# Causal attention of sixteen heads: four heads side by side on TensorE's column quarters, and the softmax shift as a bias column

## The edit

Four heads now share a unit of work. A unit is one key tile of 128 against 512 queries of four heads, or fewer queries on the diagonal. Heads lie on the two row halves in the scores and on the four column quarters in the products, so each stack of a head is loaded once and not twice, and a block of queries ends with four finished heads side by side: one copy, one turn of four transposes and one division for four heads, with no sum of partial results. The shift is a column of 128 partitions that the exponentials add as their bias; the 49th row, its transfers and the wait for them are gone from this path. The products read 17 columns of the values in place, where before they read 32 of a padded copy. The diagonal units come first in a block, and the other key tiles follow in falling order. The stacks of a group of four heads are loaded by blocks of 512 columns, 24 transfers each; those of the next group start when the scores of a block have been made. The diff, with the branch for unbounded norms left out (a line "..." stands for lines left out, also for removed lines that the listing above shows):

```diff
@@ -393,99 +393,88 @@
 ST = 2
 BUFS = 3
...
+QUAD = P // 32
+NG = H // QUAD
+SLOTS = 4
+SLOT = QUAD * GW
+def group_units():
+    units = []
+    for qb in reversed(range(QB)):
+        units += [(qb, GT * qb + m) for m in range(GT)]
+        units += [(qb, kt) for kt in reversed(range(GT * qb))]
+    return units
+UNITS = [(g,) + u for g in range(NG) for u in group_units()]
+NP = len(UNITS)
+def diag_of(i):
+    _, qb, kt = UNITS[i]
+    return kt - GT * qb if kt >= GT * qb else None
+def width(i):
+    return GW - P * (diag_of(i) or 0)
+def step_list():
+    steps = []
+    for i in range(NP):
+        both = width(i) <= GW // 2
+        steps += [(i, (0, 1, 2, 3))] if both else [(i, (0, 1)), (i, (2, 3))]
+    return steps
+STEPS = step_list()
+NB = len(STEPS)
+LAST_STEP = {i: u for u, (i, _) in enumerate(STEPS)}
+DIAGS = [i for i in range(NP) if diag_of(i) is not None]
+MASK_OF = {i: n for n, i in enumerate(DIAGS)}
+BLOCKS = [(g, qb) for g in range(NG) for qb in reversed(range(QB))]
+BLOCK_OF = [BLOCKS.index(UNITS[i][:2]) for i in range(NP)]
+FIRST_UNIT = {b: min(i for i in range(NP) if BLOCK_OF[i] == b) for b in range(len(BLOCKS))}
+FINAL_UNIT = {b: max(i for i in range(NP) if BLOCK_OF[i] == b) for b in range(len(BLOCKS))}
+def place_of(i, c):
+    return width(i) * (c if width(i) > GW // 2 else (0, 2, 1, 3)[c])
 def bounded_schedule():
...
+    beside, turns, nxt, at = {u: [] for u in range(1, NB + 1)}, [], 0, 0
+    def ready(u):
+        return nxt < NP and (LAST_STEP[nxt] + (diag_of(nxt) is not None) < u or u == NB)
+    for u in range(1, NB + 1):
+        while True:
+            due = turns and (turns[0][0] < u or u == NB or nxt < NP and BLOCK_OF[nxt] == turns[0][1] + 2)
+            late = ready(u) and LAST_STEP[nxt] < u - 3
+            fresh = ready(u) and (u - at > 1 or late or u == NB)
+            small = ready(u) and diag_of(nxt) == GT - 1 and at == u
+            if due and (not ready(u) or BLOCK_OF[nxt] == turns[0][1] + 2 or u == NB):
+                beside[u].append(("T", turns.pop(0)[1]))
+            elif (fresh and at != u) or small or (u == NB and nxt < NP):
+                beside[u].append(("V", nxt))
+                if nxt == FINAL_UNIT[BLOCK_OF[nxt]]:
+                    turns.append((u + 2, BLOCK_OF[nxt]))
+                nxt, at = nxt + 1, u
+            elif u < NB or nxt == NP and not turns:
+                break
     return beside
 BESIDE = bounded_schedule()
...
 LIMIT = 40.0
@@ -504,19 +493,17 @@
         qs = [pool.sb(f"qs{s}", [STACKED, T], F32R) for s in range(NSTK)]
         ks = [pool.sb(f"ks{s}", [STACKED, T], F32R) for s in range(NSTK)]
         one_row = pool.sb("one_row", [2, GW])
-        shift_row = pool.sb("shift_row", [1, GW], F32R)
+        shift_col = pool.sb("shift_col", [P, 1])
         vs = [pool.sb(f"vs{u}", [P, NT, 32]) for u in range(2)]
-        ring = pool.sb("ring", [P, RING * GW])
-        diag = [pool.sb(f"diag{n}", [P, DIAG_W]) for n in range(2)]
+        ring = pool.sb("ring", [P, SLOTS * SLOT])
         pr = [ring[:, 2 * GW * r:2 * GW * (r + 1)].rearrange("p (a q) -> p a q", a=2) for r in range(PR)]
-        none = pool.sb("none", [P, 32])
         longest = pool.sb("longest", [P, 1])
         both = pool.sb("both", [1, 2])
         product = pool.sb("product", [1, 1])
         root = pool.sb("root", [1, 1])
         bounded = pool.sb("bounded", [1, 1], I32)
-        sums = pool.sb("sums", [P, GT, D + 1])
         osb = [pool.sb(f"osb{u}", [P, GW]) for u in range(2)]
+        recips = pool.sb("recips", [P, GT, QUAD])
         mcol = pool.sb("mcol", [P, NT, QB])
         rowmax = pool.sb("rowmax", [P, NT])
         shift = pool.sb("shift", [P, 2, NT], F32R)
@@ -534,22 +521,20 @@
         o_ok, v_in, shift_ok, step, recip_ok = pool.sem("o_ok"), pool.sem("v_in"), pool.sem("shift_ok"), pool.sem("step"), pool.sem("recip_ok")
         longest_ok, lengths_ok, both_ok, product_ok, root_ok, bound_ok = (
             pool.sem(n) for n in ("longest_ok", "lengths_ok", "both_ok", "product_ok", "root_ok", "bound_ok"))
...
+        column_ok, spread_ok, ones_in = (pool.sem(n) for n in ("column_ok", "spread_ok", "ones_in"))
+        block_in = [pool.sem(f"block_in{b}") for b in range(QB)]
+        diag_seen, probs_seen, turned, o_free, zeroed = (
+            pool.sem(n) for n in ("diag_seen", "probs_seen", "turned", "o_free", "zeroed"))
+        STACK = 2 * len(Q_PARTS) * 16
+        BLOCK = 2 * NSTK * len(HALVES) * len(Q_PARTS) * 16
         SHIFT = 2 * 16
         DIAG = 2 * QB
         FIRST = head_plan(False, True)
         PLAN, LAST = head_plan(True, True), head_plan(True, False)
         N_FIRST = len(FIRST)
         N_HEAD = sum(e[0] in "MTF" for e in PLAN)
...
+        CLEARED = 1
+        ONES = NSTK * 16
         CHAIN = 2
         def rolled(eng, body):
@@ -568,179 +553,168 @@
             return N_FIRST + N_HEAD * h
...
+        def slot(i):
+            return ring[:, SLOT * (i % SLOTS):SLOT * (i % SLOTS + 1)]
         def bounded_scalar(act):
...
+            act.wait_ge(column_ok, 1)
+            for step, (i, heads) in enumerate(STEPS):
+                w = width(i) * len(heads) // 2
                 act.wait_ge(psS_ok, step + 1)
...
+                if i >= SLOTS:
+                    act.wait_ge(p_free, i - SLOTS + 1)
+                at = place_of(i, heads[0])
+                dst, src = slot(i)[:, at:at + 2 * w], scores[step % BUFS][:, :, 0:w]
+                if w == GW:
+                    src = src.rearrange("p a q -> p (a q)")
+                else:
+                    dst = dst.rearrange("p (a q) -> p a q", q=w)
+                nc.scalar.activation(dst, src, ACT.Exp, bias=shift_col[:, :]).then_inc(p_ok, 1)
         def bounded_vector(dve):
             v = nc.vector
             tri = k["tri"][:, :]
...
+            def mask(i):
+                dve.wait_ge(p_ok, LAST_STEP[i] + 1)
+                corners = slot(i)[:, 0:QUAD * width(i)].rearrange("p (c q) -> p c q", q=width(i))[:, :, 0:P]
+                v.tensor_tensor(corners, corners, tri.unsqueeze(1).to_broadcast([P, QUAD, P]), ALU.mult).then_inc(masked, 1)
+            def copy(b):
+                dve.wait_ge(p_free, FINAL_UNIT[b] + 1)
+                if b >= 2:
+                    dve.wait_ge(turned, b - 1)
+                v.tensor_copy(osb[b % 2][:, :], psO[b % 2][:, :]).then_inc(o_ok, 1)
+            def divide(b):
+                g, qb = BLOCKS[b]
+                dve.wait_ge(turned, b + 1)
+                sums = psO[b % 2][:, :].rearrange("p (t c d) -> p t c d", t=GT, d=32)
+                v.reciprocal(recips[:, :, :], sums[:, :, :, D]).then_inc(recip_ok, 1)
+                dve.wait_ge(recip_ok, b + 1)
+                v.tensor_tensor(o[:, qb * GT:(qb + 1) * GT, g * QUAD * D:(g + 1) * QUAD * D].rearrange("p t (c d) -> p t c d", d=D),
+                                sums[:, :, :, 0:D], recips[:, :, :].unsqueeze(3).to_broadcast([P, GT, QUAD, D]),
+                                ALU.mult).then_inc(o_free, 1)
+                dve.wait_ge(o_free, b + 1)
+            dve.wait_ge(spread_ok, 1)
+            v.tensor_scalar(shift_col[:, :], psO[1][:, 0:1], -SLACK, None, ALU.mult).then_inc(column_ok, 1)
+            v.memset(psO[0][:, :], 0.0).then_inc(zeroed, 1)
+            dve.wait_ge(column_ok, 1)
+            v.memset(psO[1][:, :], 0.0).then_inc(zeroed, 1)
+            for step in range(NB + 1):
+                if step < NB and LAST_STEP[STEPS[step][0]] == step and STEPS[step][0] in MASK_OF:
+                    mask(STEPS[step][0])
                 for kind, n in BESIDE.get(step, []):
                     if kind == "T":
-                        divide(*divmod(n, QB))
-                    elif n % NP in ENDS:
-                        copy(n)
+                        divide(n)
+                    elif n == FINAL_UNIT[BLOCK_OF[n]]:
+                        copy(BLOCK_OF[n])
         def bounded_tensor(pe):
             t = nc.tensor
...
+            def score(step):
+                i, heads = STEPS[step]
+                g, qb, kt = UNITS[i]
+                fresh = step == 0 or STEPS[step - 1][0] != i
+                if fresh and qb == QB - 1 and (kt == GT * qb or kt % GT == GT - 1 and kt < GT * qb):
+                    pe.wait_ge(block_in[kt // GT], BLOCK * (g + 1))
+                if step >= BUFS:
+                    pe.wait_ge(p_ok, step + 1 - BUFS)
+                q0 = GW - width(i)
+                for c in heads:
+                    half, at = HALVES[c % 2], (c // 2) * width(i) if len(heads) == QUAD else 0
+                    ins = t.matmul(scores[step % BUFS][:, c % 2, at:at + width(i)],
+                                   ks[c // 2][half:half + SROWS, kt * P:(kt + 1) * P],
+                                   qs[c // 2][half:half + SROWS, qb * GW + q0:(qb + 1) * GW], start=True, stop=True,
                                    tile_position=(half, 0))
                 ins.then_inc(psS_ok, 1)
...
+            def values(i):
+                g, qb, kt = UNITS[i]
```

(170 more changed lines are left out.)

12 lines of the change are left out of this document (removed).

## The computation

```python
x = L0_attn_query                                   # 1 x 4096 x 256
qkv = einsum('bte,fe->btf', layernorm(x), in_proj_weight)   # 16 heads, D = 16
q = q / sqrt(D)
scores = einsum('bhqd,bhkd->bhqk', q, k)
scores = where(causal, scores, -inf)
attn = softmax(scores)
out = einsum('bhqk,bhkd->bhqd', attn, v)
x = x + out @ out_proj_weight.T
# then, untouched: experts of layer 0, linear attention and experts of layer 1
```

## The kernel as it stood

| | before |
|---|---|
| time, median of 3 runs | 2654.3 us |
| profiled execution, its time | 2654.72 us |
| its span in the trace | 2652.9 us |
| TensorE busy, share of the span | 2370.1 us, 89% |
| ScalarE busy | 1557.2 us, 59% |
| VectorE busy | 1214.8 us, 46% |
| exponentials of full steps (896) | 864.3 us busy, 80.5 us idle before them |
| exponentials of diagonal steps (256) | 171.0 us busy, 22.9 us idle before them |
| ScalarE busy from 160 to 1210 us | 964.62 of 1050 us |
| granted TensorE clock from 160 to 1210 us | 1.00 |

### Its profile

One profiled execution on the slowest core, in us unless ns is written; L12 is line 12 of the kernel. 1 busy time (PEld: TensorE's weight loads), 2 busy tenths in 40 slices (PEclk: granted clock), 3 DMA queues, 4 the chain that ended last, 5 costly groups with the idle time before them and its releaser, 6 DMA issues. The chain is left out here.

```text
span 2652.9 us, 38356 instructions
## 1 busy us (share of the span) xinstructions
PE 2370.1 (89%) x15087; PEld 1347.2 (51%) x15087; DVE 1214.8 (46%) x2496; ACT 1557.2 (59%) x2199; POOL 627.0 (24%) x543
## 2 busy tenths in 40 slices
PE   8699999999999999998788659999499889839998
PEld 4333333333333333333777548888245555528997
DVE  5312222222222222223656636655477777565564
ACT  4389999999999999996432125544222222115554
POOL 0000000000000000000133445766244443433443
PEclk9889999999999999998899779999799989959999
DMA  5463333334333334302100125565300000032442
GB/s 197 151 79 48 49 49 48 49 48 49 48 49 49 48 49 48 49 1 93 69 25 24 56 65 144 133 154 117 80 17 17 17 25 24 33 115 70 111 123 37
DMA packets 107284, 176.18 MB, mean 66 GB/s; under 512 B 18776, under 2 KB 80728, under 8 KB 104024
## 3 DMA queue, kind: packets, MB, share of 16 engines
q1 hardware_dynamic: 87064, 145.61, 25.9%
q0 software_dynamic: 19968, 27.96, 6.0%
q10 hardware_dynamic: 64, 0.07, 0.0%
HBM read 123.96 MB, written 49.18 MB: 65 GB/s over the span
## 5 line engine op out<-in xcount | busy, mean ns | idle before, releaser
L592 ACT ACTIVATE att_ring<-att_scores 128x1024 f32<-128x1024 f32 x896 | 864.3, 1037 | 80.5 <-PE att_scores L655 58.9
L655 PE MATMUL att_scores<-att_qs,att_ks 49*128 49x512 f32 (+3 forms) x2304 | 482.0, 450 | 24.9 <-DMA att_ks<-att_one_row 16.5
L655 PEld LDWEIGHTS att_scores<-att_qs,att_ks 49*128 49x128 f32 x2304 | 209.3, 185 | 563.8 <-ACT att_ring L592 431.9
L680 PE MATMUL att_psO<-att_ring,att_vs 128*32 128x512 f32 x3584 | 478.7, 606 | 2.2
L604 DVE TENSOR_TENSOR att_diag<-att_diag,const_tri 128x256 f32<-128x256 f32 x256 | 104.7, 420 | 599.5 <-ACT att_diag L592 599.5
L735 POOL COPY att_vs<-values_vall 128x544 f32<-128x544 f32 x16 | 10.7, 668 | 971.5 <-PE att_psO L680 971.1
L592 ACT ACTIVATE att_diag<-att_scores 128x1024 f32<-128x1024 f32 (+1 forms) x256 | 171.0, 728 | 22.9 <-PE att_psO L680 16.1
L680 PE MATMUL att_psO<-att_diag,att_vs 128*32 128x384 f32 (+3 forms) x1024 | 144.4, 446 | 0.0
L2072 POOL TENSOR_TENSOR lin_spread<-lin_qsT,const_head 128x1024 f32<-128x1024 f32 x64 | 120.2, 1900 | 71.7 <-issue 36.5
L680 PEld LDWEIGHTS att_psO<-att_ring,att_vs 128*32 128x32 f32 x3584 | 71.2, 108 | 127.3 <-issue 95.4
L2384 PE MATMUL lin_psA<-lin_spread,lin_kexp 128*128 128x512 f32 x256 | 131.4, 640 | 4.4 <-POOL lin_spread L2072 1.2
(11 more groups left out here) (362 smaller groups left out, 3578.9 us busy)
## 6 DMA issues: line engine op xcount, KB each, us to landing
att_qs<-qparts_dram SPq DMA_DIRECT2D x90, 256.0 KB, 9.6
att_ks<-kparts_dram SPq DMA_DIRECT2D x90, 256.0 KB, 20.0
experts_w<-L_ffn_w SPq DMA_DIRECT2D x16, 1024.0 KB, 7.2
qparts_dram<-qkv_part SPq DMA_DIRECT2D x16, 512.0 KB, 4.3
kparts_dram<-qkv_part SPq DMA_DIRECT2D x16, 512.0 KB, 5.0
first_o<-L_ffn_Wg SPq DMA_DIRECT2D x16, 512.0 KB, 3.8
first_o<-L_ffn_Wu SPq DMA_DIRECT2D x16, 512.0 KB, 4.8
first_o<-L_ffn_Wd SPq DMA_DIRECT2D x16, 512.0 KB, 6.6
```

The source lines that it names most:

```text
L592: nc.scalar.activation(dst, flat(scores[step % BUFS])[:, 0:dst.shape[1]], ACT.Exp).then_inc(p_ok, 1)
L655: ins = t.matmul(flat(scores[(NB * h + u) % BUFS])[:, at:at + GW - q0], ks[h % NSTK][half:half + SROWS + 1, kt * P:(kt + 1) * P], qs[h % N ...
L680: ins = t.matmul(psO[n % 2][32 * c:32 * c + 32, GW - p.shape[1]:], vs[h % 2][:, GT * kg + c, :], p, start=m in STARTS and (qb > 0 or c == ...
```

## Expected

The prediction took ScalarE's exponentials to bound the attention. From 2654 us it took 56 for waits and 6 for diagonal work and added 15 for the start: about 2607 us, 8 times in 10 between 2585 and 2635.

## On the chip

Run time stayed within half a per cent, down by 0.27%.

The kernel takes 2646.94 us (median of 8 runs, 2642.84 to 2649.04) against 2653.61 us before; the ratio is 0.9973, with a 95% interval from 0.9962 to 0.9984. It is faster by some 7 us, or 0.3%, where 47 were forecast. The profiled span went from 2652.9 to 2646.9 us.

The account below looks back on a forecast made before the run.

Parts of the forecast that it names:

- ScalarE's waits at the ends of blocks: ScalarE idles 78 us over some 122 block ends; 32 remain, costing some 22 us, so 56 us go.
- its diagonal steps: ScalarE's diagonal exponentials: four heads cost 4.7 us in six steps instead of 4.9 in eight, saving 6 us.
- many small transfers at the start: First group's load: 192 transfers, 85 to 100 us, starve the first block of queries until 210 to 220, losing 15 us.
- the price of an exponential: ScalarE's exponentials in attention: the change keeps 896 full steps at 0.935 us each, about 835 us of the stage.

## Looking back

### Why the forecast of a clear gain was wrong in size

The forecast was a gain of 47 us, to 2607 us; measured were 2646.94, a gain of 7. The prediction left the exponentials at their price and summed three terms: ScalarE's waits at the ends of blocks (-56 us), its diagonal steps (-6), and many small transfers at the start (+15).

**The step that failed is the price of an exponential.** The prediction said that ScalarE's exponentials bound the attention, and that the change keeps the full steps of 128x1024 at 0.935 us each. That the softmax shift moved from a 49th row of the score product into the bias of the exponentials was thus put at nothing on ScalarE, without a reason. It costs. With the column as bias operand, a full step that follows another directly takes 1.005 us; without it 0.917 (eight steps in 7.44 us, the same before the change and with the new layout and no operand). This is 88 ns for every exponential, on the engine that bounds the stage. With the operand left out of the changed kernel the time fell from 2646.94 to 2564.96 us, by 82 us; with a column of zeros added as operand to the kernel before it rose by 29 us, its runs of six steps went from 5.61 to 6.14 us, and its diagonal pairs of 1024 and 256 columns from 1.31 to 1.48, which is 85 ns each, narrow ones included. The row in the score product had cost nothing to be seen in return: four score matmuls of 512 columns take 0.73 us at the full clock in both traces, with 49 rows and with 48.

```profile
1120.22 0.73 PE L655 MATMUL att_scores<-att_qs,att_ks 49*128 49x512 f32 x4
1126.29 0.73 PE L632 MATMUL att_scores<-att_qs,att_ks 48*128 48x512 f32 x4
```

The Trainium skill, "ScalarE: Activation LUTs", section "What ACT_TABLE_LOAD costs", says that each `[128,1]` pointer operand adds about 93 ns to an ACTIVATE, and that ACTIVATEs back to back overlap by about 93 ns. The runs here agree within about 10 ns: 88 ns for the operand, and 1.02 us for a step alone against 0.917 for one that follows, 0.10 us apart.

**The waits fell further than forecast.** The prediction counted 78 us of waits, 0.64 us for each block end of one head, and left 22 us for the 32 block ends of four heads; its 78 us left out 6.4 us in 30 waits of diagonal steps for their scores. ScalarE's idle time after the start was 86.8 us before and is 0 after. Part of this the slower exponentials hide, but with the operand left out it was still only some 5 us: 81 us went, where 56 were forecast. The new layout removed them; which part of it, the single turn for four heads or another, was not separated. The 22 us took a block end to cost much the same whatever the length of the block. That in a block of four times the steps the score buffers and the ring of results take up one turn of 0.66 us was only argued.

**The exponentials' own time fell further than forecast, the operand apart.** With the operand left out of the changed kernel, they took 977 us from first to last, idle time taken off, against 1005 before: 28 us less, where six had been counted, all for the diagonal. Single instructions of the two traces give the diagonal four: one that follows another directly ends 0.278, 0.491, 0.703 or 0.917 us after it for 256, 512, 768 or 1024 columns, so four heads take 4.65 us in six steps in place of 4.78 in eight, over 32 blocks. The rest the prediction did not count: a wait costs twice, its own time and the 0.10 us of overlap that the next exponential loses. ScalarE waited some 240 times ahead of its exponentials before and 44 times in the changed kernel without the operand. The difference is worth about 20 us by this estimate, and with the four this is most of the 28. The estimate also fits the kernel before with its column of zeros: 1152 times 88 ns are 101 us, and 173 waits fewer give back some 17; measured were 86.5. (A slip that does not enter the sum: 896 steps of 0.935 us are 838 us, not 835, and 0.935 holds the first step of a run, which has no overlap.)

**The start came out near the forecast, in part by luck.** 192 transfers at about 0.48 us each kept the first block of queries waiting until about 219 us, as forecast; ScalarE stood still for 26.6 us there, against 5.3 before, and began 3.1 us earlier: 18 us lost, where 15 were expected. But the slower exponentials filled some of the gaps. Without the operand the idle time there was 29.6 us, and the loss 21. With 120 transfers for the same bytes the idle time fell to 9.8 us and the kernel to 2628.19 us.

So the sum was put at -47 us. Without the operand the change brought about -89: -81 for waits, -28 for the exponentials, +21 for the start. The operand took back 82 of it: that is where the gain went. The miss of 40 us is the difference of two larger errors, 82 us for the operand and 42 us in the three terms, the other way.

What was tested and fell: that the four heads' products, reading the ring which ScalarE writes, or a head's fixed PSUM bank, slow the exponentials. In the changed kernel with the layout kept and the operand gone their pace was that of before, to the hundredth of a microsecond in eight steps. Whether another way to bring the shift, without an operand and without the row's transfers, would keep the whole 89 us was not tried; the run without the operand leaves the shift out.

### What to carry to other kernels

On the engine that bounds a stage, read the price of a changed instruction form as carefully as that of a changed amount of work: 88 ns on each of 1088 exponentials took back 82 of a gain of 89 us. Work moved from where it cost nothing to be seen (a 49th row of a matmul, 0.73 us with it and without) to the engine that bounds is not free because it rides along in the same instruction. And a fixed cost per instruction weighs differently before and after a change that removes waits: the same operand cost 29 us where ScalarE stood still at times, and 82 us where it no longer did.

### What the runs showed of the hardware

- A column as bias operand lengthened an exponential by the same 87 to 89 ns at 256, 512, 768 and 1024 columns: of those that follow another directly, from 0.278 to 0.365 us, 0.491 to 0.580, 0.703 to 0.791 and 0.917 to 1.005.
- The mean length of one instruction is not its pace. The mean of a full step of 128x1024 was 1037 ns before the change, and 1230 ns (all exponentials of that size) in the changed kernel without the operand, where eight steps in a row took the same 7.44 us. Where instructions of an engine overlap, the length of an unbroken run over its count is to be read, not the mean.
- The issue of a transfer of 16 rows on the queue of SyncE took 0.46 us at 2 KB a row and at 4 KB a row alike (twelve in 5.51 us).
